# Later zeroing of the second sum tables, and earlier ranks, in a macaron layer with a mixture of experts

## The chip, the cores and the metric

The kernel runs on one core of a Trainium2 chip. The core has five engines with an instruction stream each: TensorE (PE; its weight loads are listed apart as PEld), VectorE (DVE), ScalarE (ACT), GpSimd (POOL) and SyncE (SP), and 16 DMA engines that they share. SP issues the plain transfers, POOL the indirect ones (scatters by a table of row numbers). The metric is the device time of one execution in microseconds (us), lower is better.

## The reference

For x of 1024 tokens by 256 channels, in float32, three residual blocks follow each other:

```
x = x + 0.5 * ffn(layernorm(x))
x = x + attention(layernorm(x))
x = x + 0.5 * ffn(layernorm(x))      # the same weights as the first
...
ffn(x):   shared = (silu(x Wg') * (x Wu')) Wd' * sigmoid(x sgate')      # hidden width 704
          p = softmax(x gate');  top 4 of 16 experts per token
          out = shared + sum over the 4 of p_e * (silu(x W1e') * (x W3e')) W2e'   # hidden width 176
attention(x): gated linear attention, 2 heads of 128, chunks of 64, then rmsnorm and Wo
```

## The kernel before, in words

The three blocks run one after the other; `f` = 0 and 1 numbers the two feed-forward blocks (here the first and the second half). Every engine has a function that writes its instructions in a fixed order, and semaphores alone tie the engines together. There is no scheduler: the order in the text is the order on the engine.

A feed-forward block goes through these stages.

**Router.** PE transposes the normalized tokens and forms the router's logits. DVE turns them into the choice of 4 experts for each token (`choose`, L728 to L757). The last thing it makes for others is the table `upto` (L752), which raises `s_sel`. PE's `ranks` (L280 to L285) waits for it and sums, with three products of one pass each, how many tokens come before each one at its expert. From that DVE's `places` (L759 to L775) computes the row of each (token, expert) pair in a table of slots in DRAM. The last instruction raises `s_pos`, on which POOL's dispatch waits.

**Dispatch.** POOL issues 32 indirect transfers (L648; 8 tiles of tokens by 4 choices) that scatter token rows of 1104 bytes into the slot table. Before the first it also waits for the slot table's zeros (`s_fill`).

**Shared expert.** Meanwhile PE works through 12 units (6 pieces of the hidden width for each half of the tokens). `unit_in` multiplies by the gate part (L294) and the up part (L299; the sixth piece has both in one). ACT takes the silu (L530), DVE multiplies (L716, L718), and `unit_out` is the product with the down weights (L314). The order on PE is: in 0, in 1, ranks, out 0, and then in u, out u-1 for u = 2 to 11, then out 11. DVE does `places` ahead of its part of unit 0, and `tables` (L777 to L788) between units 1 and 2.

**Slots.** 47 tiles of 128 slots follow. SP loads tile i into one of three buffers `xs` (L246). It may do so once tile i-3 has been used, which is told by `s_hm`, raised by DVE's L801. PE transposes the tile (L325), multiplies it by its expert's W13 (L339), transposes the hidden values (L346) and multiplies by W2 (L357). On PE the transpose of tile i+1 stands between the W13 product of tile i and the W2 product of tile i-1. POOL adds each result into one of two tables of sums in DRAM with an indirect transfer (L659). Each half has its own pair of these tables, and all four must be zero before they are used.

**Combine.** SP loads the sums back (L253) and DVE adds them to x.

What sets the order around the change is SP's list (L218 to L257). All of SP's transfers go through one hardware queue (q1), POOL's through another (q0). Before the first slot tile SP issues, in this order: inputs and small tables, the shared weights, the zeros of the slot table (6.3 MiB), W13 and W2, the zeros of all four tables of sums (L235), and the weights of the attention (`WA`, `WO`, `nw`, L237 to L239).

Of the kernel before, what the change touches and what calls it, by code (L numbers as in the profile page):

```python
# [33 lines left out]
NA = 2  # L34
# [12 lines left out]
def spread(a, axis, n):  # L47

    a = a.unsqueeze(axis)
    shape = list(a.shape)  # L50
    shape[axis] = n
    return a.broadcast_to(shape)


def macaron(nc, x, w13, w2, wsh1, wsh2, wgate, wkqv, woT, normw, consts, iconsts, out):
    ctx = ExitStack()

    def sb(name, shape, dt=F32):
        return ctx.enter_context(nc.sbuf_tensor(name, shape, dt))

    def sem(name):
        return ctx.enter_context(nc.semaphore(name))

    with ctx:
# [15 lines left out]
        WA = sb("WA", [P, KD, 3 * D])  # L80
        WO = sb("WO", [P, NH, D])
        nw = sb("nw", [P, NH])
# [42 lines left out]
        def area(at, n):  # L125
# [43 lines left out]
        s_cst, s_wg, s_ws, s_we, s_wa, s_fill, s_zero, s_out = (  # L169
            sem(n) for n in "s_cst s_wg s_ws s_we s_wa s_fill s_zero s_out".split())  # L170
# [20 lines left out]
        def wait(eng, s, v):  # L191
            if v > 0:
                eng.wait_ge(s, v)

        def half(h):
            return slice(h * HALF, (h + 1) * HALF)

        def tok(t):
            return slice(t * P, (t + 1) * P)
# [14 lines left out]
        def turns_of(a):  # L214

            return len(range(a, TL, NA))

        @block.sync  # L218
        def _(sp):
            for q in range(4):  # L220
                sp.dma_start(X[:, 2 * q:2 * q + 2, :], x[:, 2 * q:2 * q + 2, :]).then_inc(s_x[q], 16)
            sp.dma_start(cst[:, :], consts).then_inc(s_cst, 16)
            sp.dma_start(ics[:, :], iconsts).then_inc(s_cst, 16)
            sp.dma_start(WG[:, :, :], wgate).then_inc(s_wg, 16)
            sp.dma_start(WS1[:, :, :, :], wsh1).then_inc(s_ws, 16)
            sp.dma_start(WS2[:, :, :], wsh2).then_inc(s_ws, 16)
            sp.wait_ge(s_set, 1)

            sp.dma_start(slots_dram.rearrange("(t p) n -> p t n", p=P), spread(zeros[:, :], 1, TL)).then_inc(s_fill, 16)
            for e in range(0, NE, 4):  # L230
                sp.dma_start(W13[:, e:e + 4, :, :], w13[:, e:e + 4, :, :]).then_inc(s_we, 16)
            sp.dma_start(W2[:, :, :, :], w2).then_inc(s_we, 16)
            for f in range(2):
                for a in range(NA):
                    sp.dma_start(sums_dram[f][a][:, :].rearrange("(t p) n -> p t n", p=P),  # L235
                                 spread(zeros[:, 0:D], 1, NT + 1)).then_inc(s_zero, 16)
            sp.dma_start(WA[:, :, :], wkqv).then_inc(s_wa, 16)  # L237
            sp.dma_start(WO[:, :, :], woT).then_inc(s_wa, 16)
            sp.dma_start(nw[:, :], normw).then_inc(s_wa, 16)  # L239

            for f in range(2):
                sp.wait_ge(s_disp, 16 * NT * TOPK * (f + 1))
                for i in range(TL):

                    wait(sp, s_hm, TL * f + i - NX + 1)
                    sp.dma_start(xs[i % NX][:, :], slots_dram[tok(i), :]).then_inc(s_xs[i % NX], 16)  # L246
                for a in range(NA):
                    sp.wait_ge(s_sum[a], 16 * turns_of(a) * (f + 1))
                for q in range(NT // 2):
                    wait(sp, s_xu, NT * 2 * f + 2 * q - 2 if q >= 2 else 0)  # L250
                    for a in range(NA):
                        rows = sums_dram[f][a][2 * q * P:(2 * q + 2) * P, :].rearrange("(t p) n -> p t n", p=P)
                        sp.dma_start(acb[q % 2][:, a, :, :], rows).then_inc(s_acb[q % 2], 16)  # L253
            for t in range(NT):
                sp.wait_ge(s_xu, 2 * NT + t + 1)
                sp.dma_start(out[tok(t), :], X[:, t, :]).then_inc(s_out, 16)
            sp.wait_ge(s_out, 16 * NT)  # L257

        @block.tensor
        def _(pe):  # L260
# [19 lines left out]
            def ranks(f):  # L280

                pe.wait_ge(s_sel, f + 1)
                pe.matmul(ps[:, 3, 0:NT * NE], ones[:, :], upto[:, :, :].rearrange("p e t -> p t e"), start=True, stop=False)
                pe.matmul(ps[:, 3, 0:NT * NE], minus_later, gt[:, :, :].rearrange("p t e -> p (t e)"), start=False, stop=True)
                pe.matmul(ps[:, 3, NT * NE:NT * NE + NE], ones[:, :], upto[:, :, NT - 1], start=True, stop=True).then_inc(s_rank, 1)  # L285

            def unit_in(f, u):
                h, j = u // NJ, u % NJ
                if u == 0:
                    pe.wait_ge(s_ws, 32)  # L290
                wait(pe, s_uh, UNITS * f + u - 1)
                last = j == NJ - 1
                for k in range(KD):
                    mm = pe.matmul(ps[:, 4 + u % 2, :], WS1[:, k, 2 * (NJ - 1) if last else j, :], XT[:, k, half(h)],  # L294
                                   start=k == 0, stop=k == KD - 1)
                mm.then_inc(s_ug, 1)
                if not last:
                    for k in range(KD):
                        mm = pe.matmul(ps[:, 6 + u % 2, :], WS1[:, k, NJ - 1 + j, :], XT[:, k, half(h)],  # L299
                                       start=k == 0, stop=k == KD - 1)  # L300
                    mm.then_inc(s_uu, 1)
# [62 lines left out]
            def ffn(f):  # L364
                for t in range(NT + 1):
                    if t < NT:
                        if f == 0 and t == 0:
                            pe.wait_ge(s_cst, 32)
                            pe.wait_ge(s_wg, 16)
                        turned(2 * f, t)  # L370
                    if t > 0:
                        logits(f, t - 1)
                unit_in(f, 0)
                unit_in(f, 1)
                ranks(f)
                unit_out(f, 0)
                for u in range(2, UNITS):
                    unit_in(f, u)
                    unit_out(f, u - 1)
                unit_out(f, UNITS - 1)  # L380

                pe.wait_ge(s_tab, f + 1)
                slot_turn(f, 0)
                e = [None] * TL
                e[0] = expert(0)
                for i in range(TL + 1):
                    if i > 0:
                        slot_hidden(f, i - 1)
                    if i < TL:
                        slot_in(f, i, e[i])  # L390
                    if i + 1 < TL:
                        slot_turn(f, i + 1)
                    if i > 0:
                        slot_out(f, i - 1, e[i - 1])
                    if i + 1 < TL:
                        e[i + 1] = expert(i + 1)
# [91 lines left out]
            pe.wait_ge(s_set, 1)  # L488
            keep_warm(6, 3)
            ffn(0)  # L490
            attention()
            ffn(1)
# [147 lines left out]
        @block.gpsimd  # L640
        def _(pool):
            def dispatch(f):
                pool.wait_ge(s_ids, 1)
                pool.wait_ge(s_fill, 16)
                pool.wait_ge(s_pos, f + 1)
                for t in range(NT):
                    for r in range(TOPK):
                        pool.indirect_dma_start(  # L648
                            out=slots_dram[:, :], out_offset=bass.IndirectOffsetOnAxis(ap=pos[:, t, r:r + 1], axis=0),
                            in_=XR[:, t, :], in_offset=None).then_inc(s_disp, 16)  # L650

            def gather_sums(f):
                pool.wait_ge(s_zero, 32 * NA)
                for i in range(TL):
                    a = i % NA
                    pool.wait_ge(s_y, TL * f + i + 1)

                    wait(pool, s_sum[a], 16 * (turns_of(a) * f + i // NA))
                    pool.indirect_dma_start(  # L659
                        out=sums_dram[f][a][:, :], out_offset=bass.IndirectOffsetOnAxis(ap=idx[:, i:i + 1], axis=0),  # L660
                        in_=ys[i % NY], in_offset=None, compute_op=ALU.add).then_inc(s_sum[a], 16)

            pool.memset(steps[:, :], 1.0).then_inc(a_steps, 1)
            pool.wait_ge(a_steps, 1)
            pool.memset(steps[:, :].rearrange("p (c n) -> p c n", n=CH)[:, :, 0], 0.0).then_inc(a_steps, 1)
            for f in range(2):
                dispatch(f)
                gather_sums(f)
# [355 lines left out]
```

## Time and profile before

| what | value |
|---|---|
| timed executions, us | 580.83, 576.23, 579.27; median 579.27 |
| the profiled execution: its time, its span | 573.43 us, 571.5 us |
| mean granted TensorE clock, of full | 0.905 |
| busy over the span: PE, DVE, POOL, ACT | 470.7, 242.3, 208.3, 124.0 us |
| plain transfers (q1) and indirect ones (q0) | 43.36 MB, 21.37 MB |

The span runs from the first to the last instruction of the program in one profiled execution. The profiled execution was some 1% below the median of the timed ones, so a difference of a few us has to be read within one execution. PE is the busy engine, but a share over the whole span mixes stages with different limits. In the slot stages (about 107 to 232 us and 425 to 550 us) PE has no idle time; in the shared stages (about 20 to 107 us and 341 to 425 us) it stands still for long.

### The profile page before, as it was taken

The page shows a single profiled execution, that of the slowest core. Times are in us where ns is not written, and L with a number is a line of the kernel's source. Part 1 is how long each engine was busy: PE and PEld are TensorE (multiplying, and loading weights), DVE is VectorE, ACT ScalarE, POOL GpSimd, SP SyncE. Part 2 cuts the span into 40 slices and gives each one's busy share as a digit, 9 for nine tenths or more (in the row PEclk, how much of TensorE's full clock was granted, in tenths as well). Part 3 has the DMA queues.
Part 4 walks back from the last instruction along what each step waited for, and adds up shares of the span by engine and source line. Part 5 has one row for each costly group of instructions (what it writes and reads, how often), then busy time and mean ns, then how long its engine had stood idle before and what let it go on. Part 6 is the DMA issues. An engine that isn't in the chain of part 4 may idle for free. (4 is left out here: it accounts for less than half of the span.)

```text
span 571.5 us, 7139 instructions
## 1 busy us (share of the span) xinstructions
PE 470.7 (82%) x1969; PEld 314.2 (55%) x1970; DVE 242.3 (42%) x737; ACT 124.0 (22%) x346; POOL 208.3 (36%) x164
## 2 busy tenths in 40 slices
PE   5979539999999999229977887976899999999950
PEld 3646225666666666114766773533556666666630
DVE  5471020345454545270676456400224454444424
ACT  3301001122222222124763231000112222222210
POOL 0037730065656565300000000775004656556550
PEclk9989859999999999658989858895999999999995
DMA  8999786066666565520000000333004666565646
GB/s 287 342 371 351 216 301 220 11 105 101 111 100 111 99 114 88 109 75 0 1 0 2 2 0 1 109 116 112 10 1 78 111 103 111 99 109 103 106 57 220
DMA packets 48791, 65.18 MB, mean 114 GB/s; under 512 B 5147, under 2 KB 44955, under 8 KB 48027
## 3 DMA queue, kind: packets, MB, share of 16 engines
q1 hardware_dynamic: 32147, 43.36, 24.0%
q0 software_dynamic: 16608, 21.37, 23.5%
q8 instruction: 19, 0.31, 0.2%
q14 instruction: 17, 0.14, 0.1%
HBM read 30.94 MB, written 33.77 MB: 113 GB/s over the span
## 5 line engine op out<-in xcount | busy, mean ns | idle before, releaser
L659 POOL DMA_INDIRECT sums<-ar,idx x94 | 145.3, 1545 | 170.0 <-DVE ar L814 129.7
L339 PE MATMUL ps<-W,ar 128*128 x376 | 131.5, 472 | 1.2 <-issue 1.2
L648 POOL DMA_INDIRECT slots<-XR,pos x64 | 62.5, 976 | 174.8 <-DVE pos L775 120.7
L357 PE MATMUL ps<-W,ar 88*128 x376 | 96.9, 380 | 1.4 <-DVE ar L807 1.4
L801 DVE SCALAR_TENSOR_TENSOR ar<-ps,xs,ar 128x176 f32<-128x176 f32 x94 | 37.7, 401 | 104.3 <-issue 89.7
L314 PE MATMUL ps<-WS,ar 128*128 128x256 f32 (+1 forms) x192 | 51.7, 418 | 35.8 <-issue 25.0
L339 PEld LDWEIGHTS ps<-W,ar 128*128 128x128 f32 x376 | 63.7, 189 | 25.3 <-issue 1.7
L541 ACT ACTIVATE ar<-ps 128x176 f32<-128x176 f32 x94 | 29.9, 318 | 188.3 <-PE ps L339 188.3
L357 PEld LDWEIGHTS ps<-W,ar 88*128 88x128 f32 x376 | 64.0, 190 | 7.4 <-issue 1.9
L314 PEld LDWEIGHTS ps<-WS,ar 128*128 128x128 f32 (+1 forms) x192 | 39.1, 208 | 52.4 <-issue 46.8
L294 PE MATMUL ps<-XT,WS 128*128 128x512 f32 x96 | 53.0, 680 | 0.0
L814 DVE COPY ar<-ps 128x256 f32<-128x256 f32 x94 | 39.9, 425 | 23.3 <-PE ps L357 21.9
L716 DVE TENSOR_TENSOR ar<-ps,ar 128x512 f32<-128x512 f32 x20 | 13.6, 689 | 82.9 <-PE ps L299 41.7
L530 ACT ACTIVATE ar<-ps 128x512 f32<-128x512 f32 (+1 forms) x24 | 14.2, 596 | 146.2 <-PE ps L294 71.2
L346 PE MATMUL ps<-cst,ar 128*88 128x128 f32 x188 | 39.4, 291 | 1.9 <-DVE ar L801 1.7
L325 PEld LDWEIGHTS ps<-cst,xs 128*128 128x128 f32 x188 | 26.2, 141 | 24.9 <-issue 14.6
L270 PE MATMUL ps<-cst,XR 128*128 128x128 f32 x48 | 14.6, 434 | 30.5 <-issue 20.2
L807 DVE COPY ar<-ps 88x256 f32<-88x256 f32 x94 | 38.6, 411 | 1.2 <-PE ps L346 1.0
L299 PE MATMUL ps<-XT,WS 128*128 128x512 f32 x80 | 39.0, 611 | 0.0
L536 ACT ACTIVATE ar<-ps 128x256 f32<-128x256 f32 x94 | 36.1, 384 | 6.9 <-PE ps L325 6.9
L325 PE MATMUL ps<-cst,xs 128*128 128x128 f32 x188 | 36.0, 273 | 0.0
L346 PEld LDWEIGHTS ps<-cst,ar 128*88 128x88 f32 x188 | 15.5, 122 | 27.5 <-DVE ar L801 26.6
(126 smaller groups left out, 395.6 us busy)
## 6 DMA issues: line engine op xcount, KB each, us to landing
xs<-slots SPq DMA_DIRECT2D x94, 138.0 KB
slots<-zeros SPq DMA_DIRECT2D x1, 6486.0 KB, 30.3
W<-w SPq DMA_DIRECT2D x4, 1408.0 KB
sums<-zeros SPq DMA_DIRECT2D x4, 1152.0 KB
back<-sums SPq DMA_DIRECT2D x16, 256.0 KB, 3.0
W<-w SPq DMA_DIRECT2D x1, 2816.0 KB
sums<-ar,idx POOLq DMA_INDIRECT x94
WS<-wsh SPq DMA_DIRECT2D x1, 1408.0 KB, 8.9
```

Of the source, the lines that this page charges most:

```text
L294: mm = pe.matmul(ps[:, 4 + u % 2, :], WS1[:, k, 2 * (NJ - 1) if last else j, :], XT[:, k, half(h)], start=k == 0, stop=k == KD - 1)
L299: mm = pe.matmul(ps[:, 6 + u % 2, :], WS1[:, k, NJ - 1 + j, :], XT[:, k, half(h)], start=k == 0, stop=k == KD - 1)
L314: mm = pe.matmul(ps[:, 2 * h + i // 2, i % 2 * D:(i % 2 + 1) * D], Hs[u % 2][rows, tok(i)], WS2[rows, j, :], start=j == 0 and i % 2 == 0, ...
L325: mm = pe.transpose(ps[:, i % 2, k * P:(k + 1) * P], xs[i % NX][:, k * P:(k + 1) * P], ident)
L339: mm = pe.matmul(ps[:, 4 + i % 2, 0:2 * FE], xt[i % 2][:, k * P:(k + 1) * P], w, start=k == 0, stop=k == KD - 1)
L346: mm = pe.transpose(ps[0:KE, 6 + i % 2, c * P:(c + 1) * P], hm[i % 2][:, c * KE:(c + 1) * KE], ident)
L357: mm = pe.matmul(ps[:, 2 + i % 2, 0:D], ht[i % 2][:, c * P:(c + 1) * P], w, start=c == 0, stop=c == 1)
L648: pool.indirect_dma_start(out=slots_dram[:, :], out_offset=bass.IndirectOffsetOnAxis(ap=pos[:, t, r:r + 1], axis=0), in_=XR[:, t, :], in_o ...
L659: pool.indirect_dma_start(out=sums_dram[f][a][:, :], out_offset=bass.IndirectOffsetOnAxis(ap=idx[:, i:i + 1], axis=0), in_=ys[i % NY], in_ ...
L801: dve.scalar_tensor_tensor(hm[i % 2], ps[:, 4 + i % 2, FE:2 * FE], row[:, bass.ds(e + R_CF, 1)], sg[i % 2], ALU.mult, ALU.mult).then_inc(s ...
L807: dve.tensor_copy(ht[i % 2], ps[0:KE, 6 + i % 2, 0:D]).then_inc(s_htc, 1)
L814: dve.tensor_copy(ys[i % NY], ps[:, 2 + i % 2, 0:D]).then_inc(s_y, 1)
```

## The change

Two edits. On SP, the zeros of the second pair of tables of sums, and the three loads for the attention, no longer stand ahead of the first slot loop. They are issued inside it, at tile 12 of the first half, after the wait for that tile's buffer and ahead of that tile's own load. POOL's wait ahead of its sums asks for the first pair alone in the first half, and for both in the second. On PE, `ranks` stands ahead of `unit_in(f, 1)` instead of behind it, in both halves.

```diff
-            for f in range(2):
+            def clear(f):
                 for a in range(NA):
                     sp.dma_start(sums_dram[f][a][:, :].rearrange("(t p) n -> p t n", p=P),
                                  spread(zeros[:, 0:D], 1, NT + 1)).then_inc(s_zero, 16)
-            sp.dma_start(WA[:, :, :], wkqv).then_inc(s_wa, 16)
-            sp.dma_start(WO[:, :, :], woT).then_inc(s_wa, 16)
-            sp.dma_start(nw[:, :], normw).then_inc(s_wa, 16)
+            clear(0)
             for f in range(2):
                 sp.wait_ge(s_disp, 16 * NT * TOPK * (f + 1))
                 for i in range(TL):
                     wait(sp, s_hm, TL * f + i - NX + 1)
+                    if f == 0 and i == 12:
+                        sp.dma_start(WA[:, :, :], wkqv).then_inc(s_wa, 16)
+                        sp.dma_start(WO[:, :, :], woT).then_inc(s_wa, 16)
+                        sp.dma_start(nw[:, :], normw).then_inc(s_wa, 16)
+                        clear(1)
                     sp.dma_start(xs[i % NX][:, :], slots_dram[tok(i), :]).then_inc(s_xs[i % NX], 16)
...
                 unit_in(f, 0)
+                ranks(f)
                 unit_in(f, 1)
-                ranks(f)
                 unit_out(f, 0)
...
-                pool.wait_ge(s_zero, 32 * NA)
+                pool.wait_ge(s_zero, 16 * NA * (f + 1))
```

SP's list from the zeros of the first pair on (`sums_0` and `sums_1` are the two tables of a pair; `xs<-slots` are the loads of slot tiles):

```order
 L235 DMA sums_0<-zeros 128x9x256
 L235 DMA sums_1<-zeros 128x9x256
+L251 DMA xs<-slots 128x276 x12
+L247 DMA WA<-wkqv 128x1536
+L248 DMA WO<-woT 128x512
+L249 DMA nw<-normw 128x2
 L235 DMA sums_0<-zeros 128x9x256
 L235 DMA sums_1<-zeros 128x9x256
-L237 DMA WA<-wkqv 128x1536
-L238 DMA WO<-woT 128x512
-L239 DMA nw<-normw 128x2
-L246 DMA xs<-slots 128x276 x47
```

Twelve slot tiles are now loaded first; then come five transfers, and the load of tile 12 stands behind them.

PE at the start of the shared stage, before (L294 and L299 are `unit_in`, L283 to L285 `ranks`, L314 `unit_out`):

```order
L294 MATMUL ps<-XT,WS 128x512 x2
L299 MATMUL ps<-XT,WS 128x512 x2
L294 MATMUL ps<-XT,WS 128x512 x2
L299 MATMUL ps<-XT,WS 128x512 x2
L283 MATMUL ps<-upto,ones 128x128
L284 MATMUL ps<-gt,cst 128x128
L285 MATMUL ps<-upto,ones 128x16
L314 MATMUL ps<-WS,ar 128x256 x4
```

And now, with every line number five higher:

```order
L299 MATMUL ps<-XT,WS 128x512 x2
L304 MATMUL ps<-XT,WS 128x512 x2
L288 MATMUL ps<-upto,ones 128x128
L289 MATMUL ps<-gt,cst 128x128
L290 MATMUL ps<-upto,ones 128x16
L299 MATMUL ps<-XT,WS 128x512 x2
L304 MATMUL ps<-XT,WS 128x512 x2
L319 MATMUL ps<-WS,ar 128x256 x4
```

The three products of `ranks` moved ahead of the four of `unit_in(f, 1)`, and nothing else on PE moved.

## Rows read from the trace of the kernel before

**Rows 1.** Timeline, first half: start us, us, engine line op names [idle before <-releaser].
```profile
24.63 1.88 PE L294 MATMUL ps<-XT,WS 128*128 128x512 f32 x4
25.00 0.42 DVE L752 TENSOR_TENSOR_SCAN upto<-cst,ce 128x128 f32<-128x128 f32 x1
...
28.07 0.62 PE L283 MATMUL ps<-upto,ones 128*128 128x128 f32 x2
...
32.83 3.63 PE L314 MATMUL ps<-WS,ar 128*128 128x256 f32 x8 [3.78 <-DVE ar L716]
...
36.42 1.14 POOL L648 DMA_INDIRECT slots<-XR,pos  x1 [35.21 <-DMA slots<-zeros]
```

**Rows 2.** Timeline, the same place in the second half.
```profile
346.63 0.42 DVE L752 TENSOR_TENSOR_SCAN upto<-cst,ce 128x128 f32<-128x128 f32 x1
...
347.57 1.88 PE L294 MATMUL ps<-XT,WS 128*128 128x512 f32 x4
...
351.00 0.62 PE L283 MATMUL ps<-upto,ones 128*128 128x128 f32 x2
...
355.76 2.50 PE L314 MATMUL ps<-WS,ar 128*128 128x256 f32 x8 [3.78 <-DVE ar L716]
355.82 0.99 POOL L648 DMA_INDIRECT slots<-XR,pos  x1 [120.72 <-DVE pos L775]
```

**Rows 3.** Timeline, first half, units 6 and 7 of the shared expert.
```profile
55.22 1.88 PE L294 MATMUL ps<-XT,WS 128*128 128x512 f32 x4
...
72.72 0.60 ACT L530 ACTIVATE ar<-ps 128x512 f32<-128x512 f32 x1 [17.72 <-remote]
...
76.25 0.96 POOL L648 DMA_INDIRECT slots<-XR,pos  x1 [0.30 <-issue]
...
81.33 3.75 PE L314 MATMUL ps<-WS,ar 128*128 128x256 f32 x8 [16.96 <-issue]
...
81.96 0.60 ACT L530 ACTIVATE ar<-ps 128x512 f32<-128x512 f32 x1 [8.65 <-remote]
```

**Rows 4.** Timeline, second half, units 5 to 7.
```profile
388.48 0.59 ACT L530 ACTIVATE ar<-ps 64x512 f32<-64x512 f32 x1 [16.39 <-remote]
...
395.43 0.96 POOL L648 DMA_INDIRECT slots<-XR,pos  x1 [0.30 <-issue]
...
401.17 1.08 ACT L530 ACTIVATE ar<-ps 128x512 f32<-128x512 f32 x2 [12.10 <-remote]
...
402.64 1.97 PE L314 MATMUL ps<-WS,ar 128*128 128x256 f32 x8 [3.18 <-DVE ar L716]
...
407.87 1.89 PE L314 MATMUL ps<-WS,ar 128*128 128x256 f32 x8
```

**Rows 5.** Timeline of PE's next tile, then of SP's loads: slot tile 12, first half.
```profile
138.16 0.38 PE L325 MATMUL ps<-cst,xs 128*128 128x128 f32 x2
...
133.99 0.32 SPq L246 DMA_DIRECT2D xs<-slots  x1
```

**Rows 6.** Stretches: us, engines' busy us (instructions), clock, DMA share, GB/s.
```profile
84.00:88.00 4.00, 4.00 (x8) 2.02 (x7) 0.16 (x1) 0.00 (x0) 0.00 (x0) 0.57 1.02 358
...
53.00:81.00 28.00, 11.36 (x34) 5.89 (x32) 1.21 (x2) 1.19 (x2) 18.42 (x20) 0.75 0.83 245
376.00:401.00 25.00, 15.38 (x34) 7.78 (x32) 0.69 (x1) 0.59 (x1) 15.52 (x17) 0.73 0.33 113
```

**Rows 7.** DMA view: issues with KB each and median us to landing.
```profile
sums<-zeros SPq DMA_DIRECT2D x4, 1152.0 KB
...
out_t<-X SPq DMA_DIRECT2D x8, 128.0 KB, 2.6
...
WA<-wkqv SPq DMA_DIRECT2D x1, 768.0 KB, 7.9
...
WO<-woT SPq DMA_DIRECT2D x1, 256.0 KB, 6.0
```

**Rows 8.** DMA view of 110 to 232 us: queue, packets, MB, share of 16 engines.
```profile
q0 software_dynamic: 6471, 5.90, 42.8%
```

## The prediction

> **What bounds the kernel now.** I read the timeline of the two shared stages first, then the waits of ScalarE and PE in them, then the slot loop with SP's loads, and last the DMA views. The span is the sum of stages that follow each other, so a change counts where it moves the end of its own stage.
>
> *The start of the shared stage.* In the first half `upto` is done at 25.42 and PE is free of unit 0 at 24.63, but `ranks` stands behind unit 1 and starts at 28.07. Then PE has nothing until VectorE has done `places` and units 0 and 1: `unit_out` of unit 0 starts at 32.83, after 3.78 us of standing, and takes 3.63 us [rows 1] where the same group takes 1.89 at full clock [rows 4]. In the second half it is the same: `upto` ready at 347.05, `ranks` at 351.00, `unit_out` at 355.76, taking 2.50 [rows 2]. The first dispatch differs. In the first half it waits for the zeros of the slot table and starts at 36.42 [rows 1]; in the second it follows the positions at once, at 355.82 [rows 2].
>
> *The hold.* Later in that stage completions of PE reach the other engines late. The gate product of unit 6 starts at 55.22 and takes 1.88, yet ScalarE works on it at 72.72, and on unit 7 at 81.96 [rows 3]. In the second half unit 5 waits 16.39 us until 388.48, and units 6 and 7 until 401.17 [rows 4]. The releaser is given as "remote", so the profile doesn't say what it is. But the end has a pattern: POOL's last dispatch ends at 77.21 and 396.39, and the hold ends 4.75 and 4.78 us later [rows 3, 4]. It is not bandwidth: the DMA engines are 0.83 busy in the first hold and 0.33 in the second [rows 6], and the distance is the same. From POOL's first dispatch to the end it is 45.5 and 45.4 us. So I read it as tied to POOL's 32 issues, and what is left for PE after the hold (from `unit_out` of unit 6, at 81.33 and 402.64) sets the end of the stage.
>
> *The slot loop.* PE has no idle time there. The load of tile 12 is issued at 133.99, and PE transposes that tile at 138.16 [rows 5]. A transfer of 128 KB lands in 2.6 us [rows 7]; the tile's 138 KB are near it. So the slack is 138.16 - 133.99 - 2.6 = 1.6 us.
>
> **The change part by part.**
>
> *Taken out ahead of the loops: zeros of two tables and three loads.* Gain 0. They were the tail of SP's list, PE's first slot tile came at about 107, and the transfers ahead of them in the queue (slot zeros, W13, W2, the first pair) are unchanged. The dispatch in the first half starts with the slot zeros, which stand earlier in the list. POOL's milder wait on zeros saves nothing either: its first sum waits for a tile's result. Nothing came later than it had to because of these bytes.
>
> *Put in at tile 12.* Bytes ahead of the load of tile 12 in the same queue: 2 x 1152 + 768 + 256 + 1 = 3329 KB, or 3.41 MB [rows 7] (`nw` is 128 x 2 floats). That a later transfer waits for those ahead is seen in `WA`: its own 768 KB at 358 GB/s are 2.2 us, it landed after 7.9 [rows 6, 7], behind the last zeros. The rate with zeros alone in the queue was 358 GB/s [rows 6], so 9.5 us. Meanwhile POOL's sums of tiles 8 and 9 run; later ones do not, since the W2 product of tile 10 stands behind the transpose of tile 12 on PE. Sums take 42.8% of the DMA engines [rows 8], at some 2.6 us a tile 1.1 us each, together 2.2. The stall of PE is 9.5 + 2.2 - 1.6 = **10.1 us**. Lower end: sums fully beside the zeros, 7.9. Upper end: the queue at the 245 GB/s that it reached beside the dispatch [rows 6], 13.9 - 1.6 = 12.3. I take 10.1, as a row with nothing but zeros is the nearest. Behind SP's wait stand only the loads of tiles 13 and 14; they follow tile 12 within the queue and cost nothing more.
>
> After the stall PE restarts at the lower clock, as at 81.33, where a group of 1.89 took 3.75, so +1.9; after the shorter stand at 355.76 it was +0.6 [rows 2 to 4]. I take **1.9**, with ends 0.6 and 3.8 (a second such group).
>
> *`ranks` ahead of unit 1, second half.* PE goes to `ranks` at 347.57 instead of 351.00: positions, and with them the dispatch, come **3.4 us** earlier [rows 2]. If the end of the hold rides on POOL's issues, the whole rest moves by 3.4. Unit 1 (3.4 us) then runs beside `places`, and PE's stand of 3.78 and the lower clock behind it are gone. That lead adds nothing while the hold decides. Bounds: 0, if the hold ends by something else, and 3.4 + 5.2 = 8.6, if in the hold one more unit (5.2 from one `unit_out` to the next [rows 4]) gets through.
>
> *The same, first half.* `ranks` can start at 25.45 instead of 28.07: PE stands 0.8 for `upto`, then gains 2.6. `unit_out` of unit 0 comes 2.6 earlier and runs 1.7 shorter at full clock (3.63 against 1.89), so PE is 4.3 ahead [rows 1, 4]. The dispatch doesn't move, as it waits for the slot zeros, nor does the hold's end at 81.96. So the lead counts only in units that get through before or in the hold. ScalarE's last unit in time ended at 72.72 - 17.72 = 55.0 in the first half and 388.48 - 16.39 = 372.1 in the second, 18.6 and 16.3 us after the first dispatch. Unit 6, due at 57.1 [rows 3], came late. With 4.3 less it is due at 52.8, 16.4 us after the dispatch, where neither hold had begun. So I expect unit 6 to get through and unit 7 to be first after the hold: 5.2 less the difference between its start, about 82.7 (82.0 plus VectorE's 0.7), and 81.33, so **3.8 us**. Bounds: 0, where the same unit is caught, and 5.2.
>
> *Sum.* +10.1 + 1.9 - 3.4 - 3.8 = **+4.8 us**. The profiled execution took 573.43, so 578.2 by its own time. It lies below all three timed ones (median 579.27, mean 578.8), and I count from their mean: 583.6, rounded to **583**.
>
> **A rule of the Trainium skill.** Its page "Runtime: NRT & Kernel Launch", section "Instruction fetch mechanics", says that engines fetch instructions in blocks of 256 by transfers of their own, mostly hidden. A block that comes late would also stop an engine without a releaser in the profile, which is the fourth rival below. The rows speak against it: two holds that end 4.75 and 4.78 us after POOL's last issue.
>
> **The rivals.**
>
> 1. *The same unit is caught in the first half.* PE's lead of 4.3 is less than a unit of 5.2, and the onset of the hold is known to a microsecond or two only. Then the first half gains nothing: 10.1 + 1.9 - 3.4 = +8.6, or 587.4. The point is whether ScalarE starts unit 6 before about 54 us. For it: no row shows a hold with another phase. Against it: in both halves a unit ended in time 16.3 us or more after the first dispatch.
> 2. *Both holds let a unit more through.* The second half gains 8.6 instead of 3.4: -0.4 us, or 578.4, not slower. For it: PE leads there by 3.4 plus the clock's 0.6 and more. Against it: the dispatch moves by the 3.4 too, so that the lead over the hold is small.
> 3. *Tile 12 does not wait.* If its load got past the zeros, only the gains would be left: -7.2, or 571.6, faster. Against it: `WA`'s 7.9 us.
> 4. *The hold belongs to PE's own stream* (a late block of instructions). Then it moves with PE, and all of the lead stays: 4.3 in the first half and at least 3.4 + 0.6 in the second; 10.1 + 1.9 - 4.3 - 4.0 = +3.7, or 582.5.
>
> That the change doesn't do what it says is no rival: the order on both engines is fixed by the text.
>
> **How the numbers follow.** About 1% (5.8 us) is what a measurement of this kernel can tell from no change. Forecast 0.46, rivals 1 to 4: 0.27, 0.15, 0.07, 0.05. With the bounds on stall and clock the forecast reaches from about +1 to +9, a third of it above 5.8. Slower: 0.15 of the forecast, 0.24 of rival 1, 0.01 elsewhere: 0.40. Faster: rival 3 and the lower end of rival 2: 0.08. The rest, 0.52, is within 1%. The range goes from rival 2's lower end (578.4 less 2 for a cheaper stall, 576) to rival 1 with the upper stall and clock (587.4 + 2.2 + 1.9 = 591.5); one us more below for part of rival 3: **575 to 592**.
>
> **What will show it.** Stall: PE idle for 8 to 12 us ahead of the transposition of tile 12, near 135 us in the first slot loop, SP's five issues just ahead of it, and the lower clock behind. Second half: the first dispatch 3.4 us sooner after the router, the hold's end 45.4 after that. First half: `unit_out` of unit 0 at about 30, the first dispatch still at 36.4, ScalarE on unit 6 before 54, and a hold's end still near 82. No gap at tile 12 would make the prediction wrong in its largest term, and a hold that ends at another distance from POOL's last issue would make it wrong in its second.

## The result, and the profile after

The changed kernel took 583.37 us (median of 10 timed executions, 580.65 to 585.94); the kernel before took 575.82 beside it (10, 573.33 to 580.83). The ratio of the two is **1.0114, 95% interval 1.0077 to 1.0152**, or +6.6 us (+4.4 to +8.8): slower by a little more than 1%. Ratios here and below are of the means over executions in the faster of the chip's two states (one of `e2_defer_only`, 591.78 us, was in the slower), so they differ a little from those of the medians, which here lie 7.55 us apart. The profiled execution took 583.88 us, with a span of 582.1 against 571.5 and a mean granted clock of 0.899 against 0.905.

**The stall.** SP's and PE's timelines of the changed kernel at tile 12 of the first half (start us, us, engine line op names [idle before <-releaser]):

```profile
130.66 0.33 SPq L247 DMA_DIRECT2D WA<-wkqv  x1
...
132.02 1.64 SPq L235 DMA_DIRECT2D sums<-zeros  x2
133.71 7.00 SPq L251 DMA_DIRECT2D xs<-slots  x2
...
133.55 1.43 PE L344 MATMUL ps<-W,ar 128*128 x4
146.10 0.69 PE L330 MATMUL ps<-cst,xs 128*128 128x128 f32 x2 [11.11 <-DMA xs<-slots]
...
150.65 0.38 PE L330 MATMUL ps<-cst,xs 128*128 128x128 f32 x2
```

Stretches of the same execution (us, busy us of PE, PEld, DVE, ACT and POOL with instructions, granted clock, DMA share, GB/s):

```profile
134.00:146.00 12.00, 0.99 (x4) 0.32 (x2) 0.85 (x4) 0.32 (x1) 1.54 (x1) 0.75 0.97 301
146.00:151.00 5.00, 4.90 (x15) 3.61 (x16) 0.97 (x3) 0.54 (x2) 1.54 (x1) 0.58 0.01 2
```

Before, tile 12 came without idle time [rows 5]. Now the five issues start at 130.66, the tile's own load follows at 133.71, and PE, free at 134.98, gets the tile at 146.10: **11.11 us** idle. The transpose takes 0.69 instead of 0.38, and the next tile comes 4.55 us later where the one after it takes 2.60: **1.95 us** of lower clock (0.58 of full over 146 to 151, so mostly the lower of the two levels, 1.2 GHz). The slot stage of the first half, first tile to the end of that half's sums, grew by 13.2 us in all.

**The first shared stage.** Timelines of PE, ACT and POOL in the changed kernel:

```profile
25.39 0.71 PE L288 MATMUL ps<-upto,ones 128*128 128x128 f32 x2
...
30.23 1.97 PE L319 MATMUL ps<-WS,ar 128*128 128x256 f32 x8 [0.26 <-DVE ar L721]
...
36.97 1.14 POOL L653 DMA_INDIRECT slots<-XR,pos  x1 [35.77 <-DMA slots<-zeros]
...
50.96 1.88 PE L299 MATMUL ps<-XT,WS 128*128 128x512 f32 x4
...
56.88 0.60 ACT L535 ACTIVATE ar<-ps 128x512 f32<-128x512 f32 x1 [6.87 <-remote]
...
76.37 0.96 POOL L653 DMA_INDIRECT slots<-XR,pos  x1 [0.30 <-issue]
...
82.20 1.08 ACT L535 ACTIVATE ar<-ps 128x512 f32<-128x512 f32 x2 [24.72 <-remote]
...
83.58 3.78 PE L319 MATMUL ps<-WS,ar 128*128 128x256 f32 x8 [15.45 <-DVE ar L721]
...
103.74 0.44 PE L330 MATMUL ps<-cst,xs 128*128 128x128 f32 x2
```

`ranks` stands at 25.39 instead of 28.07, `unit_out` of unit 0 at 30.23 without the stand of 3.78 [rows 1]. Unit 6 gets through the hold, if late (56.88, after 6.87 us); units 7 and 8 wait until 82.20, 4.87 us after POOL's last dispatch ended (76.37 + 0.96). The first slot tile comes at 103.74 instead of 107.07: −3.3.

**The second shared stage.** The same engines; `unit_in` of unit 0 starts at 353.02 here, and at 341.34 before:

```profile
364.03 0.99 POOL L653 DMA_INDIRECT slots<-XR,pos  x1 [119.06 <-DVE pos L780]
...
403.57 0.96 POOL L653 DMA_INDIRECT slots<-XR,pos  x1 [0.30 <-issue]
...
409.31 1.08 ACT L535 ACTIVATE ar<-ps 128x512 f32<-128x512 f32 x2 [19.10 <-remote]
...
410.77 3.75 PE L319 MATMUL ps<-WS,ar 128*128 128x256 f32 x8 [12.52 <-DVE ar L721]
414.32 2.95 PE L299 MATMUL ps<-XT,WS 128*128 128x512 f32 x4
...
436.32 0.44 PE L330 MATMUL ps<-cst,xs 128*128 128x128 f32 x2
```

The dispatch starts 11.0 us into the stage instead of 14.5 (−3.5), and the hold ends 4.78 us after POOL's last issue, as before. But PE had stood 12.52 us there, so `unit_out` of unit 6 took 3.75 and the group behind it 2.95; before, PE had stood 3.18 at that place and took 1.97 [rows 4]. From POOL's last issue to the first slot tile it is 31.8 us instead of 29.0, so the stage is only 0.7 us shorter than in the profile before.

The ledger of the two profiles: −3.3 + 13.2 − 0.7 makes +9.2 of the span's +10.6. The rest, 1.8 in combine and attention less 0.4 in the last slot stage and the tail, lies where the change has no instruction. The profile before was one of the fastest executions of its kernel (573.43, of 573.33 to 580.83), so +10.6 overstates the change; the timed runs give +6.6.

### The profile page after: what moved, and what is told of

Same layout as the page of the kernel before. It is cut to its first block and busy times, and to the rows that moved or that the text cites. A ratio compares the mean times of both kernels' runs of the same rounds, so it can differ in the third digit from the quotient of the medians.

```text
span 582.1 us, 7139 instructions
## 1 busy us (share of the span) xinstructions
PE 472.9 (81%) x1969; PEld 315.6 (54%) x1970; DVE 242.5 (42%) x737; ACT 123.8 (21%) x346; POOL 207.8 (36%) x164
## 5 line engine op out<-in xcount | busy, mean ns | idle before, releaser
L319 PE MATMUL ps<-WS,ar 128*128 128x256 f32 (+1 forms) x192 | 49.9, 406 | 33.8 <-DVE ar L721 31.1
L319 PEld LDWEIGHTS ps<-WS,ar 128*128 128x128 f32 (+1 forms) x192 | 37.8, 201 | 51.8 <-issue 30.3
L299 PE MATMUL ps<-XT,WS 128*128 128x512 f32 x96 | 52.5, 675 | 0.0
```

The source lines that it names most:

```text
L319: mm = pe.matmul(ps[:, 2 * h + i // 2, i % 2 * D:(i % 2 + 1) * D], Hs[u % 2][rows, tok(i)], WS2[rows, j, :], start=j == 0 and i % 2 == 0, ...
```

## The experiments

Two questions came out of this. Is the gain of `ranks` as small as the profiles say (−4), and what is the hold?

### Each part of the change alone

`e1_ranks_only`: the kernel before with

```diff
                 unit_in(f, 0)
+                ranks(f)
                 unit_in(f, 1)
-                ranks(f)
```

> The kernel before with the move of ranks alone. Theory (the terms as the profile after reads): first half -3.3 us, because unit 6 gets through the hold; second half -0.7 us, because the dispatch and the end of the hold come 3.4 us sooner but PE restarts at the lower clock (+2.8); together about -4 us, 0.993 of before. Rival A (the prediction's own terms): -3.8 and -3.4, -7.2 us, 0.987. Rival B (the gain in the first half came from the shorter list of SP, not from ranks): about -0.7 us, no change, and the first slot tile near 107 us as before.

Measured: 566.06 us against 572.65, ratio 0.9872 (0.9827 to 0.9917), −7.3 us (−9.9 to −4.8). That is the prediction's −7.2, and −4 lies outside the interval. So the reading from one pair of profiles does not hold for the timed runs.

`e2_defer_only`: the change without those two lines on PE.

> The kernel before with the later zeros and attention weights alone, ranks where it was. Theory: nothing gained ahead of the loops (first slot tile near 107 us), a stall of 11 us ahead of the transposition of tile 12 and 2 us of lower clock behind it: +13 us, 1.023 of before. Rival (the shorter list also helps the dispatch or the hold): first slot tile 3 us sooner and +10 us or less.

Measured: 585.96 us, ratio 1.0206 (1.0151 to 1.0261), or +11.8 us (+8.6 to +14.9); the forecast for stall and clock was 12.0. ACT and PE in this run, where `ranks` stands as before:

```profile
66.88 0.60 ACT L535 ACTIVATE ar<-ps 128x512 f32<-128x512 f32 x1 [12.65 <-remote]
...
142.74 0.69 PE L330 MATMUL ps<-cst,xs 128*128 128x128 f32 x2 [9.85 <-DMA xs<-slots]
```

Unit 6 comes to ACT at 66.88, not at 72.72 as before [rows 3], and its first slot tile comes at 101.54, not at 107.07, though PE and POOL have the same instructions up to there. Its second shared stage took 86.6 us, not 84.0. So which unit the hold catches, and when it lets one through, differs by up to 5.5 us in a half between profiles with the same order on PE and POOL, and the profile before was late in the first half and early in the second. In the second half nothing else differs. In the first, SP's list is shorter in e2, so that this part is argued and not shown; for it, the DMA share from 70 to 81 us is 0.80 in e2 and 0.79 before, and e3 below, which has the shorter list too, took no less than e1. In the five profiles with `ranks` ahead (this change, e1, e3, e4 and the first half of e9) the first slot tile came at 101.77 to 103.74, and in the four of them without e9 the second stage took 81.8 to 83.3.

### The same bytes in small pieces, and one place later

`e3_spread`: the change, but the 3.4 MB go out in 24 pieces (`WA` in 4, `WO` in 2, each table of zeros in 9), one behind each load of tiles 12 to 35; `nw` stays ahead of the loop.

```diff
-                    if f == 0 and i == 12:
-                        ...
                     sp.dma_start(xs[i % NX][:, :], slots_dram[tok(i), :]).then_inc(s_xs[i % NX], 16)
+                    if f == 0 and 12 <= i < 12 + len(pieces):
+                        pieces[i - 12]()
```

> The change with the same bytes in 24 pieces of 128 to 192 KB, one behind each load of tiles 12 to 35 (the 1 KB of norm weights goes early). Theory (the stall is one queue's order and its 3.4 MB ahead of one load): each piece delays the next load by 0.5 us, under the slack of 1.6, so no stall; the time is that of ranks alone, about -4 us. Rival (the stall is the DMA engines' load beside the sums, whoever waits in the queue): the pieces add up, +5 us or more over ranks alone, with waits of PE at many tiles.

Measured: 566.52 us, ratio 0.9886 (0.9837 to 0.9935): the time of `ranks` alone. No two tiles of the first half are more than 3.1 us apart. The bytes cost nothing that these runs can tell when no load has to stand behind all of them.

`e4_behind_load`: the five transfers stand one line lower, behind the load of tile 12.

> The change with the five transfers issued just behind the load of tile 12 instead of ahead of it. Theory (queue order): tile 12 is on time, the load of tile 13 stands behind the 3.4 MB, and is needed 2.6 us later: a stall of 11.1 - 2.6 = 8.5 us, now ahead of tile 13. Rival (load on the DMA engines, not order): a stall of 11 us as before, spread over tiles 12 and 13.

Measured: one execution, 582.6 us. SP and PE:

```profile
129.97 0.49 SPq L248 DMA_DIRECT2D WA<-wkqv  x1
...
131.45 4.99 SPq L235 DMA_DIRECT2D sums<-zeros  x2
136.48 5.49 SPq L245 DMA_DIRECT2D xs<-slots  x3
...
147.15 0.69 PE L330 MATMUL ps<-cst,xs 128*128 128x128 f32 x2 [10.66 <-DMA xs<-slots]
```

Tile 12 now comes on time and tile 13 waits, which confirms the order within the queue. The size missed: the stall is 10.66, not 8.5. PE is ready for tile 13 at 6.5 us after `WA`'s issue instead of 4.3 for tile 12, but from that issue to the tile it took 17.2 us instead of 15.4, with SP held for 4.99 us over the two tables' issues instead of 1.64. One sum more of POOL ran within that time (three issues against two, some 1.1 us of DMA each by the prediction's estimate); the rest of the 1.8 us by which the drain was longer isn't settled.

### The hold

All of the following build on `e1_ranks_only` (566.06) unless said otherwise.

`e5_warm`: extra products on PE where it stands in the hold.

```diff
+                if u == NJ:
+                    keep_warm(64, 3)
                 pe.wait_ge(s_uh, UNITS * f + u + 1)
```

> Built on the kernel before with ranks alone moved up. 64 extra matmuls of 128x512 bf16 (results not used; 13.7 us at full clock by count of columns) stand on PE ahead of the wait of unit_out of unit 6 in both halves, where PE stood 17.53 and 16.77 us. Theory (what the second-half term of the prediction left out is the lower clock behind the stand, as out(6) took 3.78 and 3.75 us and the next group 2.56 and 2.31 instead of 1.89 and 1.88): the hold ends where it did, 4.8 us after POOL's last dispatch, out(6) and the group behind it take 1.9 us each, so -2.5 us in each half, together -5 against ranks alone (566.1 -> 561). Rival (the hold keeps PE's own instructions back, so that added ones wait in it too): out(6) starts up to 13.7 us later in each half, 566 -> 575 to 593. Second rival (the clock behind has another cause than the stand): no change, 566.

Measured: 589.49 us, ratio 1.0233 (1.0189 to 1.0277). The first rival holds. PE's timeline:

```profile
60.07 2.54 PE L263 MATMUL ps<-warm 128*128 128x512 bf16 x11
64.02 0.38 PE L263 MATMUL ps<-warm 128*128 128x512 bf16 x1 [1.41 <-issue]
...
67.52 0.38 PE L263 MATMUL ps<-warm 128*128 128x512 bf16 x1 [2.42 <-issue]
...
80.81 11.79 PE L263 MATMUL ps<-warm 128*128 128x512 bf16 x43 [0.82 <-issue]
92.44 1.89 PE L316 MATMUL ps<-WS,ar 128*128 128x256 f32 x8
```

The extra products wait for nothing, yet between 62 and 81 us they run one at a time, up to 2.8 us apart; once the hold is over the remaining 43 run in 11.8 us. So in the hold PE gets through its own instructions slowly (shown here for these extra products). It is not only that its completions are told late, as the prediction read it. `unit_out` behind the stand took 1.89 instead of 3.78, so it is the stand that brings the lower clock; but it came some 10 us late (92.44, against 82.65 in e1).

`e9_late_dispatch`: POOL's second dispatch waits for one more unit.

```diff
                 pool.wait_ge(s_pos, f + 1)
+                if f == 1:
+                    pool.wait_ge(s_uh, UNITS + 3)
```

> Built on the kernel before with ranks alone moved up. POOL's dispatch of the second half alone waits in addition for the product of unit 2 on VectorE, which ended at 354.6 where the dispatch started at 347.2: 7.4 us later. Theory (the hold hangs on POOL's issues): onset and end move by 7.4, ScalarE's first unit after the hold at about 399.7 instead of 392.3, still 4.8 us after POOL's last issue, and one or two units more get through before it, so the first slot tile of that half comes 3 earlier to 2.2 later. Rival (the hold hangs on PE's own stream, at a place in it): the same unit waits, and ends near 392 whatever POOL does; the time is unchanged within 0.3 us but for that.

Measured: 570.28 us, ratio 0.9900 (0.9867 to 0.9932). POOL and ACT:

```profile
355.11 0.99 POOL L650 DMA_INDIRECT slots<-XR,pos  x1 [125.21 <-DVE ar L718]
...
370.76 0.60 ACT L530 ACTIVATE ar<-ps 128x512 f32<-128x512 f32 x1 [4.08 <-PE ps L294]
...
394.35 0.96 POOL L650 DMA_INDIRECT slots<-XR,pos  x1 [0.30 <-issue]
...
398.88 0.60 ACT L530 ACTIVATE ar<-ps 128x512 f32<-128x512 f32 x1 [27.52 <-remote]
400.46 0.60 ACT L530 ACTIVATE ar<-ps 128x512 f32<-128x512 f32 x1 [0.99 <-remote]
```

PE's instructions are those of e1, the dispatch starts 7.9 us later (355.11, 347.21 in e1), and the hold goes with it: unit 6 gets through, and the first held unit comes at 398.88 instead of 392.33, 3.6 us after POOL's last issue ended, the second at 400.46, 5.2 us after it. So the distance of 4.8 isn't a constant, but the hold follows POOL's issues and not a place in PE's stream. The stage became 3.6 us longer, 1.4 more than the worse end of what was expected.

`e6_pace_short` and `e7_pace_long`: one memset of 128x224, or two, with a wait for each, ahead of every dispatch issue.

```diff
+            def pace(n):
+                for _ in range(n):
+                    pool.memset(idle[:, :], 0.0).then_inc(s_idle, 1)
+                    paced[0] += 1
+                    pool.wait_ge(s_idle, paced[0])
...
                     for r in range(TOPK):
+                        pace(1)
                         pool.indirect_dma_start(
```

> Built on the kernel before with ranks alone moved up. One POOL memset of 128x224 f32 (about 0.3 us) with its wait stands ahead of each of the 64 dispatch issues, so that they come about every 1.7 us instead of 1.27: first half from 36.6 to about 90 us, second from 347.5 to about 401. Theory A (the hold comes from POOL issuing without a gap; with gaps PE's completions get through): no stand of 17 us on PE before out(6), and the slot loop waits for the dispatch instead, first slot tile near 93 us instead of 102.7, similar in the second half: 566 -> about 545 to 552. Theory B (the hold lasts as long as issues run and ends 4.8 us after the last): ends near 95 and 406 instead of 81.3 and 392.3, 566 -> about 586 to 594, less 5.2 for each unit that gets through before an onset that is also later. Theory C (the hold has a length of its own, about 45 us from the first issue): unchanged, 566.

> As the run with one memset, but two ahead of each issue, so that issues come about every 2.1 us: first half from 37 to about 103, second from 348 to about 414. Theory A (gaps let completions through): no stand before out(6); the dispatch's end sets the first slot tile, near 106 us instead of 102.7 and 6 to 10 us after the other's in the second half too, 566 -> 565 to 575 with PE idle for SP's first load of slots instead of for out(6). Theory B (hold lasts as long as issues run): ends near 108 and 419, 566 -> 600 to 620, less 5.2 for each unit that gets through first. Theory C (length of its own): about 570 at most.

Measured: 544.90 us, ratio **0.9437** (0.9384 to 0.9491), with one; 558.87, ratio 0.9697 (0.9645 to 0.9749), with two. The run with one, POOL, ACT, PE and SP:

```profile
37.52 0.30 POOL L648 MEMSET idle<- 128x224 f32 x1
38.09 0.99 POOL L659 DMA_INDIRECT slots<-XR,pos  x1 [0.28 <-POOL idle L648]
...
58.86 0.60 ACT L532 ACTIVATE ar<-ps 128x512 f32<-128x512 f32 x1 [4.96 <-PE ps L296]
64.02 0.60 ACT L532 ACTIVATE ar<-ps 128x512 f32<-128x512 f32 x1 [4.56 <-PE ps L296]
...
84.39 0.96 POOL L659 DMA_INDIRECT slots<-XR,pos  x1 [0.28 <-POOL idle L648]
...
94.62 0.66 PE L327 MATMUL ps<-cst,xs 128*128 128x128 f32 x2 [11.50 <-issue]
...
81.50 4.46 SPq L239 DMA_DIRECT2D WA<-wkqv  x1
...
87.31 1.06 SPq L241 DMA_DIRECT2D nw<-normw  x1
91.07 16.90 SPq L248 DMA_DIRECT2D xs<-slots  x7
```

Stretches of both halves, of this run from the start to the end of the dispatch, and then of e1 from the start of the dispatch to the end of the hold (columns as above):

```profile
37.00:84.00 47.00, 46.12 (x148) 27.50 (x146) 9.78 (x19) 5.36 (x9) 38.63 (x62) 1.00 0.92 314
346.00:395.00 49.00, 49.00 (x156) 29.16 (x155) 13.90 (x22) 5.96 (x10) 40.17 (x63) 1.00 0.26 90
```

```profile
37.00:81.00 44.00, 28.11 (x85) 15.38 (x83) 4.77 (x9) 2.38 (x4) 30.14 (x32) 0.88 0.91 300
347.00:392.00 45.00, 29.87 (x92) 17.21 (x92) 9.38 (x15) 2.38 (x4) 31.06 (x32) 0.88 0.32 110
```

An issue every 1.54 us instead of 1.27, and there is no hold: PE is busy 46.12 of 47 us and all of 49, where it was busy 28.11 of 44 and 29.87 of 45. DMA share and rate are much the same, so it isn't the DMA bandwidth. With two memsets the dispatch, which then ends at 95.33 and 405.59, simply sets the first slot tile 3.7 and 3.8 us behind it.

In the run with one, PE has done its shared work at 83.1 and stands 11.50 us: SP is still issuing `WA`, `WO` and `nw` until 88.4, and the first slot load is issued at 91.07. What the change defers is now on the path, as the next pair tests.

`e10_paced_spread` and `e11_tiny_spread`: e3's edit and the pacing together; in e11 the memset is 128x1.

> One memset ahead of each dispatch issue, ranks moved up, and the deferred bytes in 24 pieces behind the loads of tiles 12 to 35. With the hold gone PE is done with the shared stage at 83.1 and stood 11.5 us until 94.62 in the run with the memset alone; SP issued WA, WO and nw there until 88.4 and the first slot load at 91.07, though POOL's last issue ended at 85.35. Theory (deferral gained nothing only because the hold covered the transfers ahead of the first slot load): the first slot tile comes 3.8 us after POOL's last issue, as in the second half of that run, near 89 instead of 94.6, less lower clock behind: 545 -> 538 to 540. Rival (the dispatch's own bytes, with the weights still ahead of them, set that start): first slot tile near 94 again, 545.

> As the paced and spread run, but the memset is 128x1 (0.10 us on POOL), so that an issue comes about every 1.35 us instead of 1.54: dispatches end near 79.5 and 389. Theory A (any wait between POOL's issues is gap enough): no hold, the first slot tiles come when PE is done with the shared stage (about 84 and 398), 4 to 5 us earlier in the first half and 1 in the second: about 534. Theory B (the gap has to have a length between 0.1 and 0.3 us): the hold is back in both halves, ending 4.8 us after the last dispatch, and the time is near 566.

Measured: e10 **538.13 us** (536.6 to 539.66), ratio **0.9382** (0.9339 to 0.9425); e11 542.56, ratio 0.9483 (0.9432 to 0.9534). SP and PE in e10, then ACT and PE in e11:

```profile
86.75 13.13 SPq L258 DMA_DIRECT2D xs<-slots  x6
...
88.92 0.66 PE L339 MATMUL ps<-cst,xs 128*128 128x128 f32 x2 [6.29 <-issue]
```

```profile
70.01 0.60 ACT L544 ACTIVATE ar<-ps 128x512 f32<-128x512 f32 x1 [9.99 <-PE ps L308]
81.99 1.09 ACT L544 ACTIVATE ar<-ps 128x512 f32<-128x512 f32 x2 [11.38 <-PE ps L308]
...
75.02 3.78 PE L328 MATMUL ps<-WS,ar 128*128 128x256 f32 x8 [4.42 <-issue]
```

In e10 the first slot tile comes 3.7 us behind the dispatch (85.24), 5.7 earlier than in e6. This is the fastest version of the study, 6% below the kernel before, though its interval and that of e6 overlap. In e11 the issues come every 1.35 us, and neither theory holds: a weaker hold is back, with units at ACT 10 to 12 us apart from 60 us on, and none as long as 21.84 us in e1. So the length of the gap counts, and the hold ends somewhere between 1.35 and 1.54 us per issue.

`e12_after_paced` and `e13_before_paced`: the changed kernel and the kernel before, each with one memset of 128x224.

> The changed kernel with one memset of 128x224 ahead of each dispatch issue. Theory: without the hold the two parts of the change are seen as they are: the five transfers still stop tile 12, 11 us and 2 of lower clock; their absence ahead of the loops now gains the 5 to 6 us by which the first slot tile can come earlier; ranks ahead of unit 1 are in the run with the memset already. 545 + 13 - 5.5 = about 552. Rival (the bytes ahead of the loops still cover nothing): 545 + 13 = 558, first slot tile near 94.6.

> The kernel before, ranks behind unit 1, with one memset of 128x224 ahead of each dispatch issue. Theory (moving ranks gained in the first half only through the unit that got past the hold): without the hold the first half ends the same, near 94.6 for the first slot tile, as the dispatch waits for the slot zeros; in the second half dispatch and PE both come 3.4 to 4 us later than with ranks moved up: 545 + 3.4 to 4 = about 549. Rival (ranks gain in both halves by PE's shorter path): 552 to 553.

Measured: e12 554.75 us, ratio 0.9651 (0.9593 to 0.9708); e13 548.02, ratio 0.9557 (0.9498 to 0.9616). PE in e12, then in e13:

```profile
89.57 0.66 PE L332 MATMUL ps<-cst,xs 128*128 128x128 f32 x2 [6.81 <-issue]
...
133.28 0.69 PE L332 MATMUL ps<-cst,xs 128*128 128x128 f32 x2 [11.01 <-DMA xs<-slots]
```

```profile
95.19 0.66 PE L327 MATMUL ps<-cst,xs 128*128 128x128 f32 x2 [8.14 <-issue]
```

Without the hold the deferral brings the first slot tile from 94.62 (e6, which has `ranks` ahead too) to 89.57, 5.1 us that were hidden before, and still loses 11.01 at tile 12. The time of e12 lies between the two forecasts; it is the row of 89.57 that speaks for the first. `ranks` is the difference between e13 and e6. In their profiles it gains 0.6 us in the first half (95.19 to 94.62) and 3.9 in the second stage (68.1 to 64.1 us from `unit_in` of unit 0 to the first slot tile). The times say only 3 to 7 us, as the two were taken in different sessions: 3.1 by the medians (548.02 to 544.90), 0.0120 or some 7 us by the ratios to the kernel before in each. So without the hold the first half has next to nothing to gain, which fits a gain there by the unit that gets past the hold.

## Why the prediction was right, point by point

- **The total.** 583 was forecast (its sum is 583.6), 583.37 came. That they are so close is luck: the forecast counted from 578.8, and the mean of the kernel before turned out 2.1 us lower, while the difference turned out 1.8 us larger. The difference is the better test: +4.8 forecast, +6.6 (+4.4 to +8.8) measured. The parts measured apart, 11.11 + 1.95 of the profile and −7.3 of e1, make +5.8.
- **Deferral ahead of the loops, 0.** Right for this kernel. The reason given, that nothing came late because of these bytes, was incomplete: the hold covered them, and without it they are worth some 5 us at the first slot tile (e12 against e6).
- **Stall, 10.1.** 11.11 in the change, 9.85 in e2, 11.01 in e12; within the bounds. In the change the term that was a little small is the drain: from `WA`'s issue to the tile 15.4 us, where 9.5 + 2.2 + 2.6 = 14.3 were reckoned, at 301 GB/s in the stretch instead of 358. The slack, 4.3 − 2.6 = 1.7, was as expected (1.6).
- **Lower clock, 1.9.** 1.95.
- **`ranks`, second half, −3.4.** Dispatch 3.5 earlier, hold's end 4.78 us after the last issue: the mechanism is as forecast. The two profiles show only −0.7, because PE restarted at the lower clock, which cost 2.8 that the term didn't have. That looks like an accident of the profile before: e2, with `ranks` unmoved, has the lower restart too (a stand of 9.37, then 3.75), and 31.7 us behind POOL's last issue, as much as the change has. Against e2's stage of 86.6 the change's 83.3 is 3.3 shorter.
- **`ranks`, first half, −3.8.** −3.3 between the profiles; unit 6 got through and unit 7 was first after the hold, as forecast. The step that missed is when: unit 6 was to be on ACT before 54 and came at 56.88. Its gate product starts at 50.96, and ACT takes the units ahead of the hold 1.92 us after that start, so it was held for some 4 us: the onset of the hold was set too late. Already in the profile before, unit 5, which the prediction took as in time, came to ACT 0.7 us late (after 5.28 us idle, where the units ahead of it have 4.56). And the row of 72.72, the base of this term, is one case: e2 had 66.88 at that place and its first slot tile at 101.54, so that against e2 the change would have lost 2.2 us in this half. How the −7.3 that e1 measured divides between the halves stays open, and its agreement with −7.2 is no proof of either term.
- **The bounds of the reading.** The prediction took the hold's phase from one execution, as it said that no row showed another. Profiles with the same order on PE and POOL (before and e2) differ by up to 5.5 us in one half, more than either of its `ranks` terms.
- **Rivals.** 1 (same unit caught) and 3 (no wait) did not come; the time alone doesn't tell 1 from the forecast, as its +8.6 lies within the interval too, but unit 6 at 56.88 and e1's −7.3 do. 2 (both holds a unit further) did not either: units 6 and 7 of the second half still came only after the hold. 4, the hold as a matter of PE's own stream, is excluded as far as its place goes: against e1, e9's edit on POOL alone moved it, and e6's edit on POOL alone took it away. The Trainium skill, "Runtime: NRT & Kernel Launch", section "Instruction fetch mechanics", describes the fetch of an engine's instructions as its own queue's work, mostly hidden. By that rule a hold that came from this fetch alone would stay at its place in PE's stream, and e9's rows disagree. Yet e5's single products, up to 2.8 us apart, show that PE's instructions themselves go slowly there. Whether POOL's issues delay that fetch, no run here tests.

What PE and POOL's issues share is not settled. The distance of the issues decides (1.27 us: PE stands up to 19 us at a time; 1.35: 4.4; 1.54: less than 1 us in the 47 of the dispatch), and the DMA share doesn't.

## What to carry to other kernels

Transfers put into a loop's queue ahead of a prefetch cost here their whole drain less the prefetch's slack, and a stretch at the lower clock behind it; cut into pieces behind the loads they cost nothing. Work that "gains nothing" behind a wait has a price that shows once the wait goes, so look for what makes the longest stand before trading on its phase: here a memset and a wait ahead of each of POOL's issues were worth more than the whole change. And take a wait whose releaser the profile can't name from several executions, as its phase may differ in each.

## What the runs showed of the hardware

- POOL's indirect transfers, issued back to back (0.96 us each, 1.27 us apart, 32 in a row), held PE from some 15 to 18 us after the first issue until 3.6 to 5.2 us after the last ended, at a DMA share of 0.91 and of 0.32 alike (e1). With gaps of 0.58 us between issues it was gone (e6), with 0.39 us it was weaker (e11).
- In the hold PE ran independent products singly, 0.7 to 2.8 us apart, and 43 of them in 11.8 us right after it (e5).
- An issue of SP can take long while much is in flight: that of `WA` took 4.46 us in e6 and 0.33 in the changed kernel. In e6 the first slot load went at 91.07, 5.7 us after POOL's last issue ended; with those transfers deferred (e10) it went at 86.75, 1.5 us after.
